# Every second product block as three f32r matmuls of split parts, and two key quarters in place of four

### What is the reference?

```python
def _lap_mul(A, x):
    d = 1.0 / jnp.sqrt(jnp.sum(A, axis=-1))
    return d[:, None] * (A @ (d[:, None] * x))
z = _lap_mul(A, x) @ W1 + b1
z = jax.nn.leaky_relu(z, negative_slope=0.1)
sq = jnp.sum(z * z, axis=-1)
d2 = sq[:, None] + sq[None, :] - 2.0 * (z @ z.T)
S = jnp.exp(-jnp.sqrt(jnp.maximum(d2, 0.0) + 1e-10) / (2.0 * sigma))
order = jnp.argsort(-S, axis=-1)
ranks = jnp.argsort(order, axis=-1)
S = jnp.where(ranks < k, S, 0.0)          # k = 4 neighbours per row
A2 = S + A
out = _lap_mul(A2, x) @ W2 + b2
# result: layernorm(x + out)
```

### Which lines change?

Of the 144 blocks multiplied beside the scores, every second one (the last of each pair of blocks, 72 blocks, 288 units) is done in parts. GpSimd copies the block of adj to an f32r tile ahigh in two halves and writes the rest, block minus ahigh, over the block in its ring slot as f32r; it also splits the upper half of ycur into yhigh and ylow, once in each group. TensorE does three f32r matmuls in place of the f32 one: yhigh x ahigh, ylow x ahigh, yhigh x rest. ahigh has one buffer; its first half is given back by the second unit of the block, its second half by the end of the block. The space comes from y1: two key quarters are left in place of four, so the copy of scan e waits for FIND_INDEX8 of scan e - 2. GpSimd's other work in this stage is placed by scan number.

```diff
+    def in_parts(n):
+        return n < HEAD and n % BPG == BPG - 1
...
+        early_y = sb("early_y", [P, 2 * QW])
+        ahigh = sb("ahigh", [P, QW], F32R)
+        yhigh = sb("yhigh", [P, 2, TPB, D], F32R)
+        ylow = sb("ylow", [P, 2, TPB, D], F32R)
...
-            return early_keys[e % 2] if e < EARLY_SCANS else keys[:, e % NQ, :]
+            return early_keys[e % 2] if e < EARLY_SCANS else keys[:, e % 2, :]
 
         def keys_held_by(e):
 
-            if e < EARLY_SCANS or e == EARLY_SCANS:
-                return e - 2
-            return e - NQ if e - NQ >= EARLY_SCANS else -1
+            return -1 if e == EARLY_SCANS + 1 else e - 2
...
+            def row_parts(p):
+
+                pool.wait_ge(ycur_ready, p + 1)
+                late = ycur[:, p % 2, TPB:, :]
+                pool.tensor_copy(yhigh[:, p % 2], late).then_inc(yparts, 1)
+                pool.wait_ge(yparts, 2 * p + 1)
+                pool.tensor_tensor(ylow[:, p % 2], late, yhigh[:, p % 2].bitcast(F32), ALU.subtract).then_inc(yparts, 1)
+
+            def block_parts(n):
+
+                c = n // BPG
+                slot, landed, count = a_slot(n)
+                pool.wait_ge(landed, count)
+                for half in range(2):
+                    cols = slice(half * HW, (half + 1) * HW)
+                    if c and half == 0:
+                        pool.wait_ge(ahalf_used, c)
+                    if c and half == 1:
+                        pool.wait_ge(prod_ready, c + IBS)
+                    pool.tensor_copy(ahigh[:, cols], slot[:, cols]).then_inc(ahigh_ready, 1)
+                    pool.wait_ge(ahigh_ready, 2 * c + half + 1)
+                    pool.tensor_tensor(ring_low[:, n % R2, cols], slot[:, cols], ahigh[:, cols].bitcast(F32),
+                                       ALU.subtract).then_inc(alow_ready, 1)
...
+                acols = slice(jt * BLK, (jt + 1) * BLK)
+                if in_parts(n):
+                    if jt == 0:
+                        pe.wait_ge(yparts, 2 * (g + 1))
+                    if jt % 2 == 0:
+                        pe.wait_ge(alow_ready, 2 * (n // BPG) + jt // 2 + 1)
+                    yh, yl = yhigh[:, g % 2, jt, :], ylow[:, g % 2, jt, :]
+                    ah, al = ahigh[:, acols], ring_low[:, n % R2, acols]
+                    pe.matmul(pp[:, par, c, :], yh, ah, start=False, stop=False)
+                    pe.matmul(pp[:, par, c, :], yl, ah, start=False, stop=False)
+                    mm = pe.matmul(pp[:, par, c, :], yh, al, start=False, stop=(k == GT - 1))
+                    if jt == 1:
+                        mm.then_inc(ahalf_used, 1)
+                else:
+                    mm = pe.matmul(pp[:, par, c, :], ycur[:, g % 2, k, :], a[:, acols],
+                                   start=(k == 0), stop=(k == GT - 1))
```

More of the change, by code:

```diff
@@ L120, in chains_by, with scan_of_unit @@
         return units_by(2 * e + 1) // (TPB * BPG)
+    def scan_of_unit(unit):
+        return next(e for e in range(FIRST_SCAN, SCANS) if units_by(2 * e + 1) > unit)
+    def in_parts(n):
+        return n < HEAD and n % BPG == BPG - 1
     table_at = {}
@@ L189, in gnn_resnorm @@
         aggT = sb("aggT", [P, N])
-        y1 = sb("y1", [P, NT * D])
+        lent = ExitStack()
+        y1 = maker(lent)("y1", [P, NT * D])
+        lent.close()
+        early_y = sb("early_y", [P, 2 * QW])
+        ahigh = sb("ahigh", [P, QW], F32R)
+        yhigh = sb("yhigh", [P, 2, TPB, D], F32R)
+        ylow = sb("ylow", [P, 2, TPB, D], F32R)
         w1 = sb("w1", [P, D])
@@ L257, in gnn_resnorm @@
         ycur_tail = sem("ycur_tail")
+        yparts = sem("yparts")
+        ahigh_ready = sem("ahigh_ready")
+        alow_ready = sem("alow_ready")
+        ahalf_used = sem("ahalf_used")
         nb_ready = sem("nb_ready")
@@ L302, in gnn_resnorm @@
         s23 = maker(both)
-        ring2 = s23("ring2", [P, R2, WB])
+        lent = ExitStack()
+        ring2 = maker(lent)("ring2", [P, R2, WB])
+        lent.close()
+        ring_low = s23("ring_low", [P, R2, WB], F32R)
         cand = s23("cand", [P, EARLY * GT, NQ * TOP])
@@ L525, in _ @@
+            LEAD = 3
+            table_scan = {p: e for e, p in table_at.items()}
             pool.wait_ge(zl_done, NB)
             load_xt(0)
[L527 to L535, removed]
+            row_weights(0)
+            scaled_rows(0)
@@ new lines, in _ @@
+            row_parts(0)
+            for e in range(FIRST_SCAN - LEAD, SCANS):
+                for p in range(NG - 1):
+                    if p and e == group_ends[p] + 5:
+                        row_weights(p)
+                    if 1 <= p < NG - 2:
+                        given_back = scan_of_unit((p - 1) * GT * STEP_BLOCKS * TPB) + 8 if p > 1 else 0
+                        if e == max(group_ends[p] + 6, given_back):
+                            scaled_rows(p)
+                            row_parts(p)
+                    if e == table_scan[p] + 4:
+                        store_table(p)
+                    if e == table_scan[p] + 7 and p < NG - 2:
+                        load_xt(p + 1)
+                for n in range(HEAD):
+                    if in_parts(n) and e == scan_of_unit(n * TPB) - LEAD:
+                        block_parts(n)
@@ L538, in _ @@
+            row_weights(NG - 1)
+            store_table(NG - 1)
             pool.wait_ge(gram_ready, 2 * SCANS)
@@ L809, in a_unit @@
                 k = b * TPB + jt
-                mm = pe.matmul(pp[:, par, c, :], ycur[:, g % 2, k, :], a[:, jt * BLK:(jt + 1) * BLK],
-                               start=(k == 0), stop=(k == GT - 1))
+                acols = slice(jt * BLK, (jt + 1) * BLK)
[14 more added lines that the diff above has]
+                                   start=(k == 0), stop=(k == GT - 1))
                 if jt == TPB - 1:
```

### What did one profiled run look like?

The page is one execution under the profiler, slowest core; times in us unless marked ns, Lnnn a source line. Parts: engine busy times, 40 slices in busy tenths (PEclk is TensorE's granted clock), DMA queues, the critical chain, the costliest instruction groups (busy, mean ns, idle before and its releaser), DMA issues.

```text
span 2853.4 us, 22521 instructions
## 1 busy us (share of the span) xinstructions
PE 2609.8 (91%) x7780; PEld 1446.5 (51%) x7780; DVE 2097.7 (74%) x2280; ACT 1144.8 (40%) x1259; POOL 336.1 (12%) x354
## 2 busy tenths in 40 slices
PE   0457989999999999986999999999999999999996
PEld 0123434444445655554666666666666665444443
DVE  5888877666625866559999999999999989223276
ACT  0000000000004655448777777777777776000000
POOL 0000000000000000000000000000000000677750
PEclk9778999999999999999999999999999999999998
DMA  9999888777635455540344443444344344999995
GB/s 368 388 394 412 369 353 339 292 311 294 280 129 210 148 192 179 205 170 15 133 163 160 157 148 135 168 148 157 139 154 162 139 156 155 354 360 368 364 340 179
DMA packets 123168, 662.35 MB, mean 232 GB/s; under 512 B 14256, under 2 KB 39344, under 8 KB 47536
## 3 DMA queue, kind: packets, MB, share of 16 engines
q1 hardware_dynamic: 95776, 627.28, 57.9%
q0 software_dynamic: 10352, 24.66, 2.6%
q10 hardware_dynamic: 16928, 8.98, 1.1%
HBM read 652.48 MB, written 8.39 MB: 232 GB/s over the span
## 4 chain that ended last, share of the span: by engine, by line
PE 58%; issue 32%; POOL 5%; DVE 3%; ACT 2%; DMA 0%; POOLq 0%; DVEq 0%; ACTq 0%
PE pp L810 23%; PE pp L765 9%; PE gb L751 8%; PE gb L753 8%; PE gb L752 8%; POOL rows L547 5%; DVE cand_at L1020 1%; DVE cand L1008 1%; ACT y L610 1%; ACT aggT L610 1%; PE gb L709 0%; PE pp L737 0%; PE pp L826 0%; PE pp L722 0%; PE gb L861 0%
## 5 line engine op out<-in xcount | busy, mean ns | idle before, releaser
L1008 DVE MAX8 cand<-y 128x8 f32<-128x2048 f32 x224 | 512.6, 2288 | 123.2 <-ACT y L610 122.5
L751 PE MATMUL gb<-zTh 128*128 128x512 f32 x1024 | 573.5, 560 | 27.2 <-ACT gb L602 27.2
L610 ACT ACTIVATE y<-gb 128x1024 f32<-128x1024 f32 x448 | 457.7, 1022 | 308.0 <-PE gb L753 302.9
L888 DVE TENSOR_TENSOR acc<-acc,ring 128x2048 f32<-128x2048 f32 x202 | 463.0, 2292 | 155.8 <-DMA ring<-adjb 153.5
L810 PE MATMUL pp<-ring,ycur 128*128 128x512 f32 x1152 | 559.2, 592 | 1.0 <-issue 1.0
L602 ACT ACTIVATE gb<-sqb 128x1024 f32<-128x1024 f32 x512 | 526.6, 1029 | 16.6 <-PE gb L780 0.3
L1020 DVE FIND_INDEX8 cand_at<-cand,y 128x8 uint32<-128x2048 f32 x224 | 511.8, 2285 | 0.3 <-issue 0.3
L753 PE MATMUL gb<-zTh,zTl 128*128 128x512 f32 x1024 | 405.8, 396 | 0.0
L752 PE MATMUL gb<-zTl,zTh 128*128 128x512 f32 x1024 | 404.7, 395 | 0.0
L810 PE MATMUL pp<-a_tail,ycur 128*128 128x512 f32 x896 | 388.0, 595 | 0.0
L709 PE MATMUL gb<-ring,y 128*128 128x512 f32 x704 | 326.5, 619 | 51.4 <-ACT d_all L567 27.4
(11 more groups left out here) (108 smaller groups left out, 1243.5 us busy)
## 6 DMA issues: line engine op xcount, KB each, us to landing
ring<-adjb SPq DMA_DIRECT2D x452, 1024.0 KB, 5.0
a_tail<-adjb SPq DMA_DIRECT2D x112, 1024.0 KB, 7.2
aggT<-adjb SPq DMA_DIRECT2D x26, 1024.0 KB, 12.7
ycur<-x SPq DMA_DIRECT2D x8, 512.0 KB, 6.3
yw_table<-xw_g POOLq DMA_DIRECT2D x8, 512.0 KB, 4.5
rows<-yw_table,nb_all POOLq DMA_INDIRECT x256
xb<-x ACTq DMA_DIRECT2D x8, 512.0 KB, 11.7
out<-y_out ACTq DMA_DIRECT2D x8, 512.0 KB, 4.1
```

Of the source, the lines that this page charges most:

```text
L610: act.activation(keys_of(e)[:, h * HW:(h + 1) * HW], gb[:, 2 * h:2 * h + 2, :].rearrange("p a b -> p (a b)"), ACT.Copy).then_inc(half_read ...
L751: pe.matmul(bank, high, zTh[:, cols], start=False, stop=False, skip_group_check=True)
L888: dve.tensor_tensor(acc[:], slots1[before] if k == 1 else acc[:], slots1[slot], ALU.add).then_inc(rows_added, 1)
L1008: dve.max(best, keys_of(e)).then_inc(knn_step, 1)
```

### What were the times without the change?

| | before |
|---|---|
| median of 3 runs | 2852.16 us |
| the profiled execution, its own time | 2855.23 us |
| its span in the trace | 2853.4 us |
| mean granted TensorE clock | 0.971 |
| PE busy | 2609.8 us (91%) |
| DVE busy | 2097.7 us (74%) |
| ACT busy | 1144.8 us (40%) |
| POOL busy | 336.1 us (12%) |
| 1500 to 2300 us, beside the scores: PE busy | 795 of 800 us |
| the same stretch: DVE busy | 743.0 of 800 us |

### Did it help?

The edit saved 1.2% of the run time.

The changed kernel took 2815.42 us (median of 4 runs, 2813.47 to 2822.41) beside 2851.48 us of the kernel before on the same chip: 36.1 us less, ratio 0.9877 with a 95% interval of 0.9858 to 0.9895. Its profiled execution spans 2811.7 us, 41.7 us less than that of before.

What follows compares the result with a forecast made beforehand. TensorE was taken to set the pace beside the scores, VectorE just under it. Saving 49 us there, less 12 to 20 us for two key quarters, gave a gain of about 33 us: 2819 us, range 2804 to 2846 us.

Steps and rivals of the forecast that it cites:

- The saving on TensorE: Matmuls beside the scores: 0.69 us in place of 0.86 us a product unit, 288 units, 49 us saved in all.
- VectorE, put at 5.10 us a scan: Stage beside the scores: VectorE's own work is 5.10 us a scan, level with TensorE's 5.12 us after the change.
- Two key quarters cost 12 to 20 us: Score copy: two quarters hold less VectorE backlog, so copy and TensorE wait, losing 0.06 to 0.1 us a scan.
- the way to a slower kernel: GpSimd's passes hold up VectorE's reads of the same memory: 0.35 us more a scan, time about 2868 us.
- GpSimd keeps up: Splitting blocks: four passes of 1.9 us, at most 7.6 us a block, against some 14 us between split blocks.

### Why was the prediction right, and where not?

The main cause of the gain is that three f32r matmuls cost TensorE less than one f32 matmul, in a stage that TensorE paced: 0.69 us against 0.86 us a product unit, 288 times. With all of the change kept and only these units put back to one f32 matmul, the kernel took 2853.0 us beside 2850.8 us of the kernel before; with them it took 2815.4 us.

The traces of the runs, one of each, over the 192 scans from scan 63 to scan 255 (the stage), in us. The last column is the share of the chain of work that ended last that lies on TensorE, from 1372 to 2360 us:

| kernel | stage | VectorE busy | VectorE waits for scores | chain on TensorE |
|---|---|---|---|---|
| before | 1041.1 | 961.5 | 49.2 | 96% |
| the change | 1000.7 | 969.5 | 7.8 | 82% |
| with one f32 matmul a unit again | 1040.1 | 972.7 | 44.3 | 93% |
| with two of the three f32r matmuls | 1007.6 | 976.8 | 8.0 | 20% |
| without GpSimd's passes | 994.9 | 954.6 | 17.2 | 93% |
| passes in place and shorter, four quarters | 995.6 | 963.6 | 9.0 | 93% |
| the same, two quarters | 996.4 | 963.0 | 10.4 | 93% |
| without the passes, four quarters | 994.8 | 954.4 | 17.2 | 93% |

- **The saving on TensorE, forecast at 49 us from start distances of 0.43 and 0.23 us: held.** The timeline of the changed kernel shows one such unit, each matmul 0.23 or 0.24 us after the last (start, length, engine):

```profile
1729.09 0.39 PE L873 MATMUL pp<-ahigh,yhigh 128*128 128x512 f32 x1
1729.32 0.40 PE L874 MATMUL pp<-ahigh,ylow 128*128 128x512 f32 x1
1729.56 0.39 PE L875 MATMUL pp<-ring_low,yhigh 128*128 128x512 f32 x1
```

With GpSimd's passes left out, the stage took 994.9 us in place of 1041.1 us before, 46 of the 48 us that 0.25 us a scan makes. The Trainium skill, page "FP8 and Floating Point Precision", section "TensorE Precision Notes", says that true fp32 takes four passes through the array. The trace shows the cost and not the passes: 0.86 us against 0.23 us, a factor of 3.7, is near that.

- **VectorE, put at 5.10 us a scan, is about level with TensorE afterwards: held.** The forecast stood on TensorE at 5.12 us and VectorE at 5.10 us. Without GpSimd's passes TensorE needed 994.9 / 192 = 5.18 us, and VectorE, its waits for scores taken off, (994.9 - 17.2) / 192 = 5.09 us. In the changed kernel VectorE came to (1000.7 - 7.8) / 192 = 5.17 us. Such a sum is good to some 0.08 us only: before the change, without any passes, it gives (1041.1 - 49.2) / 192 = 5.17 us too, and one idle stretch of 6.7 us that no engine ended, and less overlap of VectorE's records where it waits more often, are part of that. So the level is shown by the runs and not by these hundredths. With two of the three new matmuls in place, 66 us less for TensorE, the kernel took 2815.7 us, the same as with all three, and the chain of work had moved to VectorE. So less work for TensorE alone gains no more. But the changed kernel is a balance and not a stage that VectorE alone paces: 82% of its chain still lies on TensorE. The forecast for the kernel with two of the three (2796 to 2807 us) took VectorE's own work as fixed at about 5.13 us; it came to 5.21 us.

- **Two key quarters cost 12 to 20 us because they hold less of VectorE's backlog: this step was wrong as it stood.** Only the number of quarters differed between two kernels that took 2808.4 us (four) and 2807.5 us (two), and between two that took 2804.9 us (four) and 2804.4 us (two). In both pairs TensorE set the pace, and VectorE's bursts of bookkeeping, though the score copy waited for a quarter 22 times in 800 us with the shorter passes, hardly reached it. The mechanism itself is seen once GpSimd's long pass makes a burst longer: after the bookkeeping operation of 2.36 us at 1717.76 us, the next score copy waited 2.76 us for the quarter:

```profile
1722.48 1.02 ACT L665 ACTIVATE y<-gb 128x1024 f32<-128x1024 f32 x1 [2.76 <-DVE cand_at L1089]
```

Whether four quarters would take back a part of what the long passes cost was not tried; by the stage times it can be no more than 1000.7 - 994.9 = 5.8 us.

- **What was lost came from GpSimd's passes instead.** The prediction had named this contention as the way to a slower kernel, with 0.35 us a scan. It happened, but only to small operations, and with a quarter of that: VectorE's products and comparisons of 256 elements, 406 ns each before, took 712 and 805 ns in the mean (up to 2.36 us while GpSimd's subtraction ran), its casts of 32 elements up to 1.46 us in place of 0.16 us, and MAX8 and FIND_INDEX8, nine tenths of VectorE's time, took 2.28 to 2.29 us as before. In the stage the passes made VectorE busy 15 us longer (969.5 against 954.6 us). Some 9 us of that filled time in which it would have waited for scores, and the stage grew by 5.8 us. By the medians, leaving the passes out gave 2804.4 us, 11 us less; where the other 5 us come from stays open, since by the traces they lie mostly ahead of the first scan, where the kernels are the same. So the price of the passes is 6 to 11 us. Shorter passes (1.90 in place of 2.40 us each) gave 2807.5 us: VectorE was busy 8 us longer than without passes, 7 of them in time that it would have waited.

- **GpSimd keeps up, at most 7.6 us a block in some 14 us: held, with a wrong term.** Four passes had been put at 1.9 us each. The subtraction took 2.40 us and the cast 1.05 us, 2 x (1.05 + 2.40) = 6.9 us in all, and GpSimd waited 351.7 us in 800 for blocks to land.

The forecast of 2819 us beside 2815.4 us measured is in part luck: a cost of 12 to 20 us was put on the quarters, which cost nothing in the runs that changed them alone, and none on the passes, which cost 6 to 11 us. The two errors were of like size, so the sum came nearer than its parts.

### What carries over to other kernels?

When two engines are almost level, price a relief of the slower one by the other's time without waits, and look first for what the change adds to that other engine. A third engine put to work "for free" isn't free if it reads the same memory: here the large single-input scans beside it kept their time, and small operations waited out what was left of its instruction. Extra work on the engine with slack costs only what exceeds its waits: 15 us more of VectorE's time made the stage 5.8 us longer, and 8 us more made it 1.5 us longer. A shallower ring between two engines cost nothing in the two pairs of runs that changed the depth alone; test depth by itself before paying memory for it, and test it beside the load that you will keep.

### What did the runs show of the hardware that had not been expected?

- A VectorE comparison over 256 elements, 0.41 us alone, took 2.36 us beside a GpSimd subtraction of 2.40 us; VectorE casts of 32 elements took up to 1.46 us beside it (0.16 us alone), and up to 2.36 us (0.17 us alone) in the run with two of the three f32r matmuls. MAX8 and FIND_INDEX8 over 2048 elements showed no change.
- GpSimd's two-input pass over 1024 columns took 2.40 us when it read a ring slot and ahigh and subtracted, and 1.90 us when it read the slot twice and added. The product of ycur and d_all over 1024 columns, one factor of d_all spread over 128 columns, took 1.90 us too, with two different sources. Whether the sources or the operation make the difference was not tried. Its cast over 1024 columns took 1.04 to 1.05 us in the mean in the runs with either pass.
- With 66 us less TensorE work, TensorE was busy 753.6 us from 1500 to 2300 us, in place of 788.9 us in the changed kernel. The granted clock was 0.97 to 0.99 in the windows of 200 us there, in place of 1.00.
